# Weighted values of cross-attention as 32-column products, one per head, in the four column quarters of TensorE's array

## The diff under test

`attend` makes, for each group of four heads, four products per context half instead of one: head g's 32 value columns are stationary and its 32 weight columns move, and the result goes to partitions 32g to 32g+31 of bank 7, so that it uses one column quarter of the array. That is 32 products a batch instead of 8. Only the wanted blocks are computed, they lie next to each other in 128 columns of the bank, and `heads` adds them in one instruction over 128 partitions instead of four over 32. The semaphore `oT_ok` counts one per batch instead of four.

```diff
@@ -597,7 +597,7 @@
                     def last_token(b):
                         dve.wait_ge(spread_ps, b + 1)
                         if not (isinstance(b, int) and b == 0):
-                            dve.wait_ge(oT_ok, HPC * b)
+                            dve.wait_ge(oT_ok, b)
                         nc.vector.tensor_tensor(olast[:, :, :], bank[6][:, 0:P].rearrange("p (c n) -> p c n", c=DC),
                                                 vlast[:, :, bass.ds(b, 1)].broadcast_to([P, DC, S]), ALU.mult).then_inc(olast_ok, 1)
 
@@ -611,14 +611,11 @@
 
                         dve.wait_ge(pv_ps, b + 1)
                         dve.wait_ge(olast_ok, b + 1)
-                        for g in range(HPC):
-                            rows = slice(g * XD, (g + 1) * XD)
-                            nc.vector.tensor_tensor(oT[rows, :, k * S:(k + 1) * S],
-                                                    bank[7][rows, :].rearrange("p (c n) -> p c n", c=DC)[:, :, g * S:(g + 1) * S],
-                                                    olast[rows, :, :], ALU.add).then_inc(oT_ok, 1)
+                        nc.vector.tensor_tensor(oT[:, :, k * S:(k + 1) * S], bank[7][:, 0:P].rearrange("p (c n) -> p c n", c=DC),
+                                                olast[:, :, :], ALU.add).then_inc(oT_ok, 1)
 
                     def bias_heads(t):
-                        dve.wait_ge(oT_ok, HPC * BPT * (t + 1))
+                        dve.wait_ge(oT_ok, BPT * (t + 1))
                         nc.vector.tensor_tensor(oT[:, :, :], oT[:, :, :], vec[:, VEC["bv"]:VEC["bv"] + DC].unsqueeze(2).broadcast_to([P, DC, P]),
                                                 ALU.add).then_inc(oT_biased, 1)
 
@@ -787,9 +784,11 @@
                         if t_sum is not None:
                             pe.wait_ge(x1_sum, t_sum)
                         for c in range(DC):
-                            cols = slice(c * P, (c + 1) * P)
                             for kt in range(2):
-                                last = nc.tensor.matmul(bank[7][:, cols], v[k % 2][:, kt, cols], pT[:, kt, c, :], start=kt == 0, stop=kt == 1)
+                                for g in range(HPC):
+                                    rows = slice(g * XD, (g + 1) * XD)
+                                    last = nc.tensor.matmul(bank[7][rows, c * S:(c + 1) * S], v[k % 2][:, kt, c * P + g * XD:c * P + (g + 1) * XD],
+                                                            pT[:, kt, c, g * S:(g + 1) * S], start=kt == 0, stop=kt == 1)
                         last.then_inc(pv_ps, 1)
 
                     def score(b, cs, begin):
@@ -835,7 +834,7 @@
                             score(b, (2, 3), begin)
                             if not begin:
                                 if not (first and k == 1):
-                                    pe.wait_ge(oT_ok, HPC * (b - 1))
+                                    pe.wait_ge(oT_ok, b - 1)
                                 attend(k - 1, b - 1, it if k == 1 and not first else None)
                     body(0, True)
                     with pe.Fori(1, NT) as it:
@@ -846,7 +845,7 @@
                     for c in range(DC):
                         last = nc.tensor.transpose(bank[2][:, c * P:(c + 1) * P], xh[:, 0, c * P:(c + 1) * P], ident[:, :])
                     last.then_inc(e["turned"], 1)
-                    pe.wait_ge(oT_ok, HPC * (NB - 1))
+                    pe.wait_ge(oT_ok, NB - 1)
                     attend(BPT - 1, NB - 1, None)
                     pe.wait_ge(e["xn_lo"], 1)
                     pe.wait_ge(e["w_lo"], 2)
```

## The program it belongs to

```
Q, K, V = proj(query, Wq, bq), proj(key, Wk, bk), proj(value, Wv, bv)   # (B, 16, S, 32)
scores = einsum('bhqd,bhkd->bhqk', Q, K) / sqrt(32)
scores = where(scores <= thr, NEG, scores)
attn = softmax(scores, axis=-1)
x = einsum('bhqk,bhkd->bhqd', attn, V)        # 32 queries, 257 keys, 32 columns per head
x = x.transpose(0, 2, 1, 3).reshape(B, S, 512)
return x @ Wo.T + bo
```

## The kernel as it stood

| | before |
|---|---|
| device time, median of 3 | 1742.86 us (1741.88 to 1743.19) |
| profiled execution, its own time | 1744.19 us |
| span of the profile | 1742.4 us, 26206 instructions |
| TensorE (PE) busy | 1679.1 us, 96%, 9296 records |
| weight loads (PEld) busy | 1439.2 us, 83% |
| VectorE (DVE) busy | 1109.1 us, 64% |
| ScalarE (ACT) busy | 854.6 us, 49% |
| GpSimd (POOL) busy | 471.6 us, 27% |
| the product in `attend` (L792) | 512 records, first at 78.3 us, last at 582.1 us |

### One profiled run, no edit

One profiled execution on the slowest core, in us unless ns is written; L12 is line 12 of the kernel. 1 busy time (PEld: TensorE's weight loads), 2 busy tenths in 40 slices (PEclk: granted clock), 3 DMA queues, 4 the chain that ended last, 5 costly groups with the idle time before them and its releaser, 6 DMA issues.

```text
span 1742.4 us, 26206 instructions
## 1 busy us (share of the span) xinstructions
PE 1679.1 (96%) x9296; PEld 1439.2 (83%) x9296; DVE 1109.1 (64%) x2234; ACT 854.6 (49%) x1195; POOL 471.6 (27%) x357
## 2 busy tenths in 40 slices
PE   7999999999999699999998999999998999999997
PEld 6899999999999588878887887887886888888886
DVE  5545545545545767654436766735465999999995
ACT  4444444444444423334334332443425788887883
POOL 1334334344344244400002443300012121121311
PEclk9999999999999899999999999999999999999999
DMA  5011011010120310022325000223423543636622
GB/s 192 25 38 37 24 36 33 28 36 26 46 73 0 111 49 1 1 85 87 95 73 188 1 1 16 82 97 137 153 99 122 179 132 77 249 97 228 236 48 67
DMA packets 35974, 143.95 MB, mean 83 GB/s; under 512 B 4992, under 2 KB 5504, under 8 KB 28672
## 3 DMA queue, kind: packets, MB, share of 16 engines
q1 hardware_dynamic: 30736, 130.98, 21.2%
q0 software_dynamic: 5168, 12.06, 3.5%
HBM read 222.72 MB, written 12.85 MB: 135 GB/s over the span
## 4 chain that ended last, share of the span: by engine, by line
PE 57%; DVE 6%; issue 1%; DMA 1%; ACT 1%; POOL 0%; SPq 0%; DVEq 0%; POOLq 0%; ACTq 0%
PE bank L88 35%; PE bank L1609 9%; PE bank L2084 7%; PE bank L1506 2%; PE bank L2090 2%; PE bank L1593 1%; DVE rc L1254 1%; DVE rs L1254 1%; DVE e_w L2011 1%; DMA A<-xh_d,token 1%; PE bank L1518 0%; PE bank L1628 0%; DVE r_xh L1231 0%; DVE r_wg L1240 0%; DMA wraw<-in_wa 0%
## 5 line engine op out<-in xcount | busy, mean ns | idle before, releaser
L2011 DVE TENSOR_TENSOR e_w<-e_raw,e_w 128x2048 fp32r<-128x2048 f32 x134 | 302.5, 2285 | 19.3 <-ACT e_w L1893 18.8
L1893 ACT ACTIVATE e_w<-e_raw 128x2048 fp32r<-128x2048 f32 x134 | 256.7, 1917 | 37.4 <-PE bank L2084 19.4
L88 PE MATMUL bank<-e_w,e_xT 128*128 128x512 f32 x1104 | 272.1, 395 | 0.0
L88 PEld LDWEIGHTS bank<-e_w,e_xT 128*128 128x128 f32 x1104 | 204.2, 188 | 42.6
L88 PE MATMUL bank<-x2T,fw 128*128 128x512 f32 x768 | 190.3, 397 | 4.7 <-DVE fw L1315 4.7
L88 PE MATMUL bank<-wv,ctx 128*128 128x512 f32 x768 | 191.0, 397 | 2.4 <-DVE kT L672 2.4
L88 PE MATMUL bank<-ctx,wk 128*128 128x258 f32 x1536 | 192.8, 285 | 0.0
L1609 PE MATMUL bank<-fw,hh 128*128 128x512 f32 x768 | 186.1, 391 | 2.6 <-DVE hh L1433 2.6
L88 PEld LDWEIGHTS bank<-ctx,wk 128*128 128x128 f32 x1536 | 187.1, 190 | 0.1
L88 PEld LDWEIGHTS bank<-x2T,fw 128*128 128x128 f32 x768 | 145.1, 190 | 36.0 <-issue 5.0
L1609 PEld LDWEIGHTS bank<-fw,hh 128*128 128x128 f32 x768 | 143.8, 188 | 34.6 <-issue 2.2
(11 more groups left out here) (253 smaller groups left out, 2776.7 us busy)
## 6 DMA issues: line engine op xcount, KB each, us to landing
e_raw<-in_we SPq DMA_DIRECT2D x138, 1024.0 KB, 5.3
fraw<-in_wf SPq DMA_DIRECT2D x64, 512.0 KB, 3.5
ctxraw<-in_ctx SPq DMA_DIRECT2D x32, 514.0 KB, 3.5
wraw<-in_wa SPq DMA_DIRECT2D x20, 512.0 KB, 4.5
X<-in_x SPq DMA_DIRECT2D x4, 512.0 KB, 7.2
acc_d<-X SPq DMA_DIRECT2D x8, 256.0 KB, 4.5
xh_d<-A SPq DMA_DIRECT2D x8, 256.0 KB, 3.7
out<-acc_d SPq DMA_DIRECT2D x4, 512.0 KB, 5.8
```

The source lines that it names most:

```text
L88: last = nc.tensor.matmul(out, lhs(t, a), rhs(t, b), start=start and n == 0, stop=n == len(steps) - 1)
L1893: nc.scalar.activation(w[pos][:, 0, :, :], raw[pos][:, :, :], ACT.Copy).then_inc(m["w_hi"], 1)
L2011: nc.vector.tensor_tensor(w[pos][:, 1, :, :], raw[pos][:, :, :], r(w[pos][:, 0, :, :]), ALU.subtract).then_inc(m["w_lo"], 1)
```

## A guess before measuring

The prediction took TensorE to bound the cross-attention without a gap. The new series would again take 1.7 us a batch, and mode changes would add 32 x 0.23 = 7 us, giving 1750 us, range 1707 to 1804 us.

## Timing with the edit

Faster: a run takes 1.2% less time than it did.

The changed kernel takes 1722.01 us (median of 4 runs, 1719.95 to 1724.62) against 1742.37 us of the kernel before, measured beside it: 20.4 us or 1.16% less, ratio 0.9884 with a 95% interval from 0.9869 to 0.9899. The forecast was 1750 us, 7 us slower than before; the measured time lies inside the range and on the other side of "before".

What follows compares the result with a forecast made beforehand.

Steps and rivals of the forecast that it cites:

- The bound: Cross-attention: TensorE alone sets the pace, busy all 66.00 us of the stretch from 216 to 282 us; VectorE busy 35.7 us.
- the price of the new series: Weighted values: 64 records of 32 stationary and 32 moving columns at about 27 ns, 1.7 us a batch again.
- the rival: Weighted values: quarters overlap two at a time, 0.61 us less per batch, 1723 us (four: 1709); faster by over 0.2%: 0.36.
- The claim on VectorE: Cross-attention: three of four additions saved, about 0.9 us a batch, buy nothing except a few tenths behind the last batch.
- The cost of changing the array's mode: Weighted values: entering and leaving a part-of-array mode costs 0.23 us a series, 7 us in all, an estimate.

## Afterwards

### Why the prediction was wrong

**The bound was right.** The forecast was 7 us slower, and the kernel became 20.4 us faster. The forecast said that TensorE alone sets the pace in the cross-attention. The gain came from there: 64 small records on TensorE replaced 16 large ones, and a series that took 1.70 us took 0.69 us. With the new products and the old four additions the kernel took 1727.9 us, about 14.5 us less than before.

**The step that failed** was the price of the new series, 64 records of 32 columns at 27 ns each, "1.7 us again" a batch. A record in one quarter of the array alone took 32 ns, so 27 was not far off; the sum over 64 records assumed that the four quarters take turns. They don't: the 64 records took 0.57 us. The main cause of the measured outcome is that the four column quarters work side by side: with the same 32-column products a record took 32 ns when all went to one quarter (kernel 1755.9 us, slower than before), 16.3 ns with two (1732.0 us), and 10.5 ns with four (1722.7 us), or 8.9 ns in the order of the change (1722.0 us). Whether the load or the product sets the 32 ns isn't shown.

**The evidence had been read and put aside.** The profile before had a series in the retention on two row halves of the array whose 16 records started 59 ns apart, although each record was as long (272 ns) as those that started about 107 ns apart on the whole array. I took only the cost of entry and exit from it and made the overlap the rival. The Trainium skill, "TensorE: Matmul & The Clock Gate", Part 3, gives such an overlap for column tiles (3 of them 2.38 times as fast at 512 moving columns); the runs agree, with 2.0 times for two and 3.0 to 3.6 times for four at 32 moving columns. The Trainium skill, on the same page under "Back-to-back issue gap", gives an issue floor of about 25 ns for 1 to 64 moving columns; the 8.9 ns here, weight loads included, are well under it, and the measurement decides.

**The rival's time was right by compensation.** The forecast's rival had 1723 us, from quarters that overlap two at a time (0.6 us a batch less); for four at a time it gave 1709 us (1.04 us a batch less). Four at a time is the true mechanism, with 0.9 us a batch; that 1722 us came out is luck, for two new waits and a longer one gave back about 9 of the 28 us:

- Where a loop turns, TensorE stood still for about 0.3 us, seven times. With the loop written out these waits were gone and the kernel took 1718.8 us, so they are the jump's. Before, the series ahead of the jump took 1.7 us and hid it; now it takes 0.7 us. The kernel with two quarters, with 1.2 us there, had one such wait, of 0.2 us.
- In seven batches VectorE's chain behind the scores became the next limit. Its bias addition, once in four batches, is held until GpSimd's multiplication ends, and takes about 0.55 us more. That was so before too; the merged addition ahead of it only lets it start earlier, so that it grew from 1.35 to 2.30 us and ends 2.71 us behind the reciprocal's start as before. TensorE comes 0.9 us earlier to the value product behind it and waited 7 times 0.65 us for the keys' low part: from the start of the last scores to the value product it was 8.31 us before, without a wait, and 8.19 us after, with it. With that addition cut to one token the waits were gone (1719.1 us), and the rest of it still took 1.77 us, until GpSimd was done, against 0.17 us with GpSimd idle. The Trainium skill, "SBUF — State Buffer", "SBUF: two separate sides", says that an operation of VectorE with two SBUF inputs and one of GpSimd that reads SBUF exclude each other for the whole instruction; the trace agrees, with the bias addition's end 0.02 to 0.55 us behind GpSimd's in every run.
- At the last batch TensorE waits for the softmax, 5.6 us instead of 4.5 us; a shorter series only lengthens that wait, and the interval doesn't shrink.

**The claim on VectorE was off by about 3 us.** The forecast said that the merged addition buys nothing. With the products of the kernel before that may hold, since TensorE never waited in the loop there; this wasn't run alone. After their change VectorE's chain has so little slack that going back to four additions cost about 3 us in the traces of the stage (5.9 us between the medians).

**The cost of changing the array's mode was right:** 0.69 us until the next work and 0.08 us more ahead of the series, less 0.57 us for 64 records, is 0.2 us a batch; 0.23 us were forecast.

What stays open: why the order of the two loops makes 8.9 or 10.5 ns. The traces don't show which quarter a record used.

### What to carry to other kernels

Where a product computes blocks that are thrown away, narrow products in separate column quarters paid off here at 32 moving columns, but only if they are spread over the quarters' partitions: with four records of a quarter in a row it was 10.5 ns a record, with one 8.9, and with all in one quarter 32, slower than the wide products. If the profile before has a series on parts of the array, take its spacing as evidence on overlap, and price the change by it. When the engine that sets the pace gets faster by a known time per batch, list the waits with less slack than that ahead of time: here a loop's jump, an addition that can't end before GpSimd's multiplication, and the last batch took back a third.

### What was unexpected of the hardware

- 128 instructions of TensorE (64 loads and 64 products of 32 by 32 columns over four quarters) passed in 0.57 us, 4.5 ns each.
- A VectorE addition on 4 elements per partition lasted 1.77 us while GpSimd worked on a tile in SBUF; with GpSimd idle the same addition lasted 0.17 us. On 512 elements it lasted 0.69 us with GpSimd idle, and 2.30 us when it started just behind GpSimd.
- The opening of the kernel has two forms, and the changed code shows both: the 32 products of L758 (L755 after) took 7.03 us in the profile before, 3.84 us after, 6.88 us with the bias addition cut, though the profile shows the granted clock at 1.00 in the slow form and 0.94 in the fast. What decides between them isn't shown; the start of the first series of weighted values differs by up to 5.4 us between the profiles (73.02 to 78.45 us), so that stages were compared from the first to the last series.
